# Two-layer graph network on one core: slot table from bf16 digits, and a reordered transition between the layers

### What is the reference?

```python
# layer 0
h = relu(layernorm(x))
o = h @ W_self + b_self
for r in range(3):
    agg = segment_sum(h[src] * (edge_type == r)[:, None], dst, 10000)
    o += relu((h + agg) @ W1[r] + b1[r]) @ W2[r] + b2[r]
x = x + o
# layer 1
h = relu(layernorm(x))
# edges and self loops, norm = dinv[src] * dinv[dst]
agg = segment_sum((h @ W_gcn)[src] * norm[:, None], dst, 10000) + b_gcn
x = x + agg @ W_dense + b_dense
```

### Which lines change?

In the head, the table's values are written as three bf16 digits (source row divided by 128, the remainder, and the column less 256) and the picks are bf16 too; the table puts them together again. Splitting W_self into its low part comes after the table, that of the first W1 is cut into chunks around the statistics of the first gathered rows. The one-hot of node groups is made after step seven instead of step nine. In the transition, the row tiles lie in other buffers and are cleared after the last `z_done`; the rectification of the tail's middle tile goes from ScalarE to VectorE; the stores of the tail wait for all three tiles; later loads are reordered. In layer 1, the additions alternate with the low parts chunk by chunk, and TensorE waits for each chunk of its first product instead of for all four.

```diff
+            xr1 = tiles_of("xr", D, F32R)
+            sb("relation_1_rest1", [128, D], F32, layer1)
+            turned1 = [sb("turned1_0", [128, KC, BN], F32, layer1)]
             x1 = tiles_of("x", D, F32)
-            sb("relation_1_rest1", [128, D], F32, layer1)
-            turned1 = [sb(f"turned1_{i}", [128, KC, BN], F32, layer1) for i in range(2)]
-            tiles1 = list(zip(x1, tiles_of("xr", D, F32R), tiles_of("select", BN, F32R)))
             index1 = [sb(f"index1_{i}", [128, 1], I32, layer1) for i in range(TILES)]
+            sb("line_rest1", [128, 80], F32, layer1)
+            tiles1 = list(zip(x1, xr1, tiles_of("select", BN, F32R)))
+            turned1.append(sb("turned1_1", [128, KC, BN], F32, layer1))
...
-            pairs = sb("pairs", [EP, 2, W, EJ], F32, at)
+            digits = sb("digits", [EP, 3, W, EJ], BF16, at)
...
-                pick = sb("pick", [EP, EJ, 2, SLOTS], F32, at)
+                pick = sb("pick", [EP, EJ, 2, SLOTS], BF16, at)
...
+        def low_chunks(dve, i, start, stop):
+            _, whole, hi, lo = weights[i]
+            dve.wait_ge(w_high, i + 1)
+            for k in range(start, stop):
+                step = dve.tensor_tensor(lo[:, k, :], whole[:, k, :], hi[:, k, :].bitcast(F32), ALU.subtract)
+            if stop == KC:
+                step.then_inc(w_low, 1)
...
                     load1(0, 0)
+                    sp.wait_ge(outs.ready, J * NB + len(TAIL))
                     for j, k in enumerate(TAIL):
-                        sp.wait_ge(outs.ready, J * NB + j + 1)
                         sp.dma_start(tail_rows(normed, j), h[0:k, j, :]).then_inc(normed_out, 16)
...
-                    store_turned(NB - 1, turned_last)
-                    sp.wait_ge(fused_up, KC)
-                    for i in range(2, RES):
-                        load1(i, i)
                     sp.wait_ge(added1, KC)
                     load_turned1(2, 0)
+                    sp.wait_ge(fused_up, KC)
+                    load1(2, 2)
+                    store_turned(NB - 1, turned_last)
+                    for i in range(3, RES):
+                        load1(i, i)
...
-                    pool.wait_ge(c_done, J * (STEPS * NB + 2))
+                    pool.wait_ge(z_done, STEPS * NB)
...
-                            outs.relu_on_scalar(act, b, h, res, range(len(TAIL)))
+                            outs.relu_on_scalar(act, b, h, res, (0, 2))
...
                         hidden(b, 7)
+                        if head:
+                            one_hot(hot_q, iota_q, NB * J, qidx).then_inc(hots_ready, 1)
...
                             transposed(b + 1, 0)
-                            if head:
-                                one_hot(hot_q, iota_q, NB * J, qidx).then_inc(hots_ready, 1)
-                            else:
+                            if not head:
...
-                        for c in range(KC):
+
+                        def add_own(c):
...
+                        add_own(0)
                         for c in range(KC):
+                            if c < KC - 1:
+                                add_own(c + 1)
                             dve.wait_ge(u_high, KC * b + c + 1)
...
                         step(dve.tensor_scalar(empty[:, :], p_slots[:, 0:W], 0.0, ABSENT, ALU.is_equal, ALU.mult))
-                        step(dve.scalar_tensor_tensor(to_src, p_slots[:, 0:W], -1.0, empty[:, :], ALU.add, ALU.add))
-                        return dve.tensor_scalar(to_col, p_slots[:, W:2 * W], -1.0, None, ALU.add)
+                        step(dve.scalar_tensor_tensor(base[:, :], p_slots[:, 0:W], 128.0, empty[:, :], ALU.mult, ALU.add))
+                        step(dve.scalar_tensor_tensor(to_src, p_slots[:, W:2 * W], -128.0, base[:, :], ALU.add, ALU.add))
+                        return dve.scalar_tensor_tensor(to_col, p_slots[:, 2 * W:3 * W], BN / 2, empty[:, :], ALU.add, ALU.add)
...
+                    floor_div(src_hi, rank, srcf, 128, 127 / 2)
+                    fma(src_lo, src_hi, -128.0, srcf)
...
-                    for i, value in enumerate((srcf, col)):
+                    for i, (value, plus) in enumerate(((src_hi, 1.0), (src_lo, 0.0), (col, -BN / 2))):
                         link(dve.scalar_tensor_tensor(
-                            pairs[:, i, :, :], value[:, :].unsqueeze(1).to_broadcast([EP, W, EJ]), 1.0,
-                            hot[:, :, :], ALU.add, ALU.mult))
+                            digits[:, i, :, :], value[:, :].unsqueeze(1).to_broadcast([EP, W, EJ]),
+                            plus, hot[:, :, :], ALU.add, ALU.mult))
...
-                    low_part(dve, 0)
                     table(1, slots, link).then_inc(slots_ready, 1)
                     dve.sem_inc(evacuated, 1)
+                    low_part(dve, 0)
...
-                    low_part(dve, 1)
+                    low_chunks(dve, 1, 0, 1)
                     stats(0)
+                    low_chunks(dve, 1, 1, 3)
                     rows.split_on_vector(dve, 0)
+                    low_chunks(dve, 1, 3, KC)
...
                     body(NB - 1, False)
+                    dve.wait_ge(outs.norm_ready, NB)
+                    dve.tensor_scalar(h[:, 1, :], res[:, 1, :], outs.scale[:, 1:2], outs.shift[:, 1:2], ALU.mult, ALU.add)\
+                        .then_inc(last_scaled, 1)
+                    dve.wait_ge(last_scaled, 1)
+                    dve.tensor_scalar(h[:, 1, :], h[:, 1, :], 0.0, None, ALU.max).then_inc(outs.ready, 1)
...
                         for k in range(KC):
+                            if j == 0:
+                                pe.wait_ge(u_ready, KC * b + k + 1)
...
                     def body1(b, turn, i, left):
-                        pe.wait_ge(u_ready, KC * (b + 1))
                         multiply(b, i, 0)
...
-                            mm = pe.matmul(p_slots[:, 0:2 * W], pick[:, i, :, :].rearrange("p a s -> p (a s)"),
-                                           pairs[:, :, :, i].rearrange("p a w -> p (a w)"),
+                            mm = pe.matmul(p_slots, pick[:, i, :, :].rearrange("p a s -> p (a s)"),
+                                           digits[:, :, :, i].rearrange("p a w -> p (a w)"),
```

More of the change, by code:

```diff
@@ L123, in build_program @@
             sb("relation_0_w1", [128, KC, D], F32, at)
-            pairs = sb("pairs", [EP, 2, W, EJ], F32, at)
+            digits = sb("digits", [EP, 3, W, EJ], BF16, at)
             hot = sb("hot", [EP, W, EJ], BF16, at)
             more_slots = sb("more_slots", [128, 2, W], I32, at)
-            empty = sb("empty", [128, W], F32, at)
+            empty, base = sb("empty", [128, W], F32, at), sb("base", [128, W], F32, at)
             iota_s = sb("iota_s", [EP, SLOTS], F32, at)
@@ L425, in build_program @@
                 sb("before_xr", [128, D + 8], F32, at)
-                srcf, dstf, typef, blk, col, bucket = (
-                    sb(n, [EP, EJ], F32, at) for n in ("srcf", "dstf", "typef", "blk", "col", "bucket"))
+                srcf, dstf, typef, blk, col, bucket, src_hi, src_lo = (
+                    sb(n, [EP, EJ], F32, at) for n in ("srcf", "dstf", "typef", "blk", "col", "bucket", "src_hi", "src_lo"))
                 ints, iota_w = sb("ints", [EP, 3, EJ], I32, at), sb("iota_w", [EP, W], F32, at)
@@ L446, in build_program @@
             u_bank = [*sum_bank, *hid_bank]
-            p_rank, p_cols, p_count, p_slots = (out_bank[i][:, k:k + n] for i, k, n in ((0, 0, W), (1, 0, 64), (0, 64, W), (1, 128, 2 * W)))
+            p_rank, p_cols, p_count, p_slots = (out_bank[i][:, k:k + n] for i, k, n in ((0, 0, W), (1, 0, 64), (0, 64, W), (1, 128, 3 * W)))
             p_bias, p_fuse, p_deg = hid_bank, out_bank[2:], sum_bank[0]
@@ L473, in build_program @@
             res_in, stored, finished = sem("res_in"), sem("stored"), sem("finished")
-            last_biased = sem("last_biased")
+            last_biased, last_scaled = sem("last_biased"), sem("last_scaled")
             normed_out, turned_made, turned_out = sem("normed_out"), sem("turned_made"), sem("turned_out")
@@ L632, in store_rounds @@
                             with pool.Fori(0, rounds) as k:
-                                pool.wait_ge(slots_out, 4 * (k + 1))
+                                pool.wait_ge(slots_out, 5 * (k + 1))
                                 pool.dma_start(slots_dram[k], more_slots[:, :, :]).then_inc(slots_stored, 16)
@@ L926, in turn_normed @@
                         for j in nodes_of:
-                            dve.wait_ge(outs.ready, J * (b + 1) + min(j + 1, nodes))
+                            dve.wait_ge(outs.ready, J * (b + 1) + (j + 1 if nodes == J else nodes))
                             dve.transpose(to[:, :, j, :], rows[:, j, :].rearrange("p (k i) -> p k i", i=SQ))\
@@ L1194, in _ @@
                         with dve.Fori(0, rounds) as k:
-                            inner = Chain(dve, slots_out, 4 * k).link
+                            inner = Chain(dve, slots_out, 5 * k).link
```

### What did one profiled run look like?

One profiled execution on the slowest core, in us unless ns is written; L12 is line 12 of the kernel. 1 busy time (PEld: TensorE's weight loads), 2 busy tenths in 40 slices (PEclk: granted clock), 3 DMA queues, 4 the chain that ended last, 5 costly groups with the idle time before them and its releaser, 6 DMA issues.

```text
span 1907.4 us, 26764 instructions
## 1 busy us (share of the span) xinstructions
PE 1872.8 (98%) x8276; PEld 1542.2 (81%) x8276; DVE 1457.7 (76%) x2932; ACT 793.4 (42%) x1348; POOL 383.5 (20%) x429
## 2 busy tenths in 40 slices
PE   7999999999999999999999999999999999899999
PEld 5778888888888888888888888888888887688887
DVE  7777787877868778687786777867778685788886
ACT  4525353353543534434344353453534544332322
POOL 1121120211202112021120211212212121322320
PEclk9999999999999999999999999999999999899999
DMA  5301230312303213032130321303213034777775
GB/s 184 120 26 52 74 106 19 113 64 61 113 13 114 74 52 117 8 114 73 53 117 8 115 74 51 117 8 117 81 48 103 20 105 155 243 270 269 267 276 185
DMA packets 130659, 199.36 MB, mean 105 GB/s; under 512 B 8859, under 2 KB 49835, under 8 KB 130256
## 3 DMA queue, kind: packets, MB, share of 16 engines
q1 hardware_dynamic: 120870, 177.45, 27.9%
q0 software_dynamic: 9600, 20.51, 3.4%
q10 hardware_dynamic: 42, 0.02, 0.0%
HBM read 125.45 MB, written 83.46 MB: 110 GB/s over the span
## 4 chain that ended last, share of the span: by engine, by line
PE 92%; DVE 5%; ACT 1%; issue 1%; DMA 0%; SPq 0%; DVEq 0%; POOL 0%; POOLq 0%; ACTq 0%
PE out_bank L283 18%; PE out_bank L284 18%; PE out_bank L285 18%; PE hid_bank L283 11%; PE hid_bank L285 10%; PE hid_bank L284 10%; PE sum_bank L1240 3%; PE sum_bank L1375 1%; PE hid_bank L1375 1%; DVE ht L920 1%; PE out_bank L1404 1%; DVE hid_lo L958 0%; ACT hid_bank L761 0%; DMA h<-in_x 0%; DVE sum_bank L945 0%
## 5 line engine op out<-in xcount | busy, mean ns | idle before, releaser
L283 PE MATMUL hid_bank<-g_hi,w_hi 128*128 128x512 f32 (+1 forms) x960 | 368.9, 384 | 1.4 <-DVE g_lo L950 0.7
L283 PE MATMUL out_bank<-w_hi,hid_hi 128*128 128x512 f32 x936 | 366.3, 391 | 3.6 <-DVE hid_lo L958 3.3
L284 PE MATMUL hid_bank<-g_lo,w_hi 128*128 128x512 f32 (+1 forms) x960 | 368.7, 384 | 0.0
L285 PE MATMUL hid_bank<-g_hi,w_lo 128*128 128x512 f32 (+1 forms) x960 | 368.6, 384 | 0.0
L285 PE MATMUL out_bank<-w_hi,hid_lo 128*128 128x512 f32 x936 | 364.8, 390 | 0.0
L284 PE MATMUL out_bank<-w_lo,hid_hi 128*128 128x512 f32 x936 | 364.8, 390 | 0.0
L958 DVE TENSOR_TENSOR hid_lo<-hid_bank,hid_hi 128x512 fp32r<-128x512 f32 x236 | 161.8, 686 | 206.7 <-ACT hid_hi L765 165.0
L761 ACT ACTIVATE hid_bank<-hid_bank,b_col 128x512 f32<-128x512 f32 x240 | 157.0, 654 | 204.9 <-PE hid_bank L285 204.4
L755 ACT ACTIVATE g_hi<-sum_bank 128x512 fp32r<-128x512 f32 x240 | 141.4, 599 | 229.4 <-DVE sum_bank L945 229.4
L920 DVE STREAM_TRANSPOSE ht<-h 32x512 f32<-32x512 f32 x304 | 213.4, 702 | 4.5
L283 PEld LDWEIGHTS out_bank<-w_hi,hid_hi 128*128 128x128 f32 x936 | 176.1, 188 | 44.7 <-DVE hid_lo L958 6.6
(11 more groups left out here) (201 smaller groups left out, 2587.6 us busy)
## 6 DMA issues: line engine op xcount, KB each, us to landing
turned<-turned SPq DMA_DIRECT2D x20, 1024.0 KB, 8.9
h<-in_x SPq DMA_DIRECT2D x19, 1024.0 KB, 5.2
res<-in_x SPq DMA_DIRECT2D x19, 1024.0 KB, 5.2
normed<-hn SPq DMA_DIRECT2D x19, 1024.0 KB, 4.3
mid<-res SPq DMA_DIRECT2D x19, 1024.0 KB, 4.4
turned<-turned SPq DMA_DIRECT2D x76, 256.0 KB, 3.9
res<-mid SPq DMA_DIRECT2D x19, 1024.0 KB, 5.6
out<-res SPq DMA_DIRECT2D x19, 1024.0 KB, 12.2
```

Of the source, the lines that this page charges most:

```text
L283: pe.matmul(bank, s_hi, m_hi, start=start, stop=False)
L284: pe.matmul(bank, s_hi, m_lo, start=False, stop=False)
L285: return pe.matmul(bank, s_lo, m_hi, start=False, stop=stop)
```

### How fast was the old version?

| what | value |
|---|---|
| median of 3 runs | 1910.02 us (1907.01 to 1910.07) |
| the profiled execution's own time | 1908.85 us |
| its span | 1907.4 us |
| mean granted TensorE clock | 0.995 |
| TensorE matmul busy | 1872.8 us (98%) |
| VectorE busy | 1457.7 us (76%) |
| ScalarE busy | 793.4 us (42%) |
| GpSimd busy | 383.5 us (20%) |
| chain that ended last, share of TensorE | 92% |
| chain that ended last, share of VectorE | 5% |

### Did it help?

About level: a run takes 0.49% less time than it did.

The changed kernel takes 1900.24 us (median of 6 runs, 1899.26 to 1901.26) against 1909.39 us before (median of 6, 1907.01 to 1910.74): a ratio of 0.9951, 95% interval 0.994 to 0.9963. The profiled execution took 1899.57 us, its span is 1898.1 us.

What follows compares the result with a forecast made beforehand. TensorE is busy for 98% of the span, so time can come out only where it waits or clocks low. Head 5.5, one-hot 1.5, alternation 3 and gap 0.7 sum to 10.7 us, so 1899 us; range 1894 to 1905.

Steps and rivals of the forecast that it cites:

- Head: Slot product in block 0's head: bf16 passes keep up with the picks, table ready some 5.6 us earlier; counted 5.5 us.
- The colder engine and the low parts behind the table: Head: weights' low parts fill VectorE's wait, products before the first aggregation start colder; within the head's 5.5 us.
- One-hot: Node groups' one-hot moves ahead of the degrees product, which waits 2.7 us; VectorE's next hidden step later; counted 1.5 us.
- Alternation: Transition to layer 1: first low part ready near 1633.8, TensorE works while the other chunks come; 3 us.
- Clearing and shared rectification: Transition: earlier clearing and a rectification shared by two engines shorten the 3.26 us gap by about 0.7 us.

Runs made afterwards that it cites:

- TensorE kept busy: The changed kernel plus seven products of 192 columns, which nobody reads, on TensorE just ahead of the slot product; 1901.51 us, ratio 0.9962.

### Why was the prediction right in sum and wrong in a step?

The forecast was 1899 us with a range of 1894 to 1905; the kernel takes 1900.24 us. The main cause of the 9.2 us gained is two parts of the change. With the float32 head of before put back alone the kernel took 1904.9 us, 4.7 us longer; with the alternation of additions and low parts taken out alone it took 1904.0 us, 3.8 us longer. Together these are 8.5 us. Set against another kernel that has both parts (the changed one with seven extra products in the head, 1901.5 us), they are 3.4 and 2.5 us, so each size is known to about 1.3 us.

- **Head, forecast 5.5 us.** The step that failed is the estimate that a bf16 pass of 180 columns takes 0.12 to 0.18 us, so that the product keeps up with the picks and ends near 27 us. It took 0.33 us, and the product ended at 30.9 us, only 2.1 us earlier than before. I had started from a pass of 60 columns whose values lie 40 bytes apart, as those of the new product do. It took 0.12 us, about 2 ns a value; at that price 180 values are 0.36 us, and I took half of that or less. With TensorE kept busy ahead of the product so that its clock stood at 1.00 up to 28 us and at 0.50 after it, a pass took the same 0.33 us throughout; with the values laid side by side it took at most 0.14 us at a clock of 0.50. So the layout sets the pass here, not the clock, and not the number of passes, which was 20 in all of these. The Trainium skill (Advanced Engine Details and Errata, SBUF Cachelines) says that accesses which go to another line of 16 bytes each time are penalised. Steps of 40 bytes do that, and the runs agree: 0.33 us against 0.14.
- **The head gained 3.4 to 4.7 us all the same**, near the forecast by luck, because a term was left out: what the clock cost in the kernel before. There TensorE waited 3.6 us ahead of the first aggregation, and its next products ran at a clock of 0.60, 11 passes from 44 to 48 us. With the old head put back it was 10 passes at 0.50; the changed kernel makes 17 at 1.00. Between the old head and the new one (with TensorE kept busy), the earlier table gives 1.1 us at the first aggregation, and the clock another 2.1 us by the second; by block 1 they are 3.7 us apart. Part of the table's lead of 2.15 us at the gather's issue was lost as GpSimd took 2.32 instead of 1.26 us to issue it. It did so in all six profiles in which VectorE's large subtraction for W_self comes behind the table and runs at that time, but that this is the reason was not tried.
- **The colder engine and the low parts behind the table.** The forecast also said that the low parts would fill VectorE's wait for the first gathered rows and that the products before the first aggregation would start on a colder engine. Both came: VectorE idles only 0.42 us ahead of these rows, and from 32 to 36 us the clock is 0.50. What the forecast did not see is that VectorE now stands idle 3.57 us ahead of the table, and that the first products with W_self start later, at 35.29 instead of 34.49 us. In the changed kernel none of this holds up the first aggregation, since TensorE still waits 0.7 us for the gathered rows behind those products.
- **One-hot, forecast 1.5 us.** The 2.7 us wait went, but TensorE now waits 2.1 us for VectorE's hidden low parts instead. With the one-hot put back after step nine the kernel took 1902.2 us, 2.0 us more than the changed kernel and 0.7 more than that with the extra products. The forecast had allowed for a later hidden step, and that came; the size is open, 0.6 us by the waits and up to 2.0 us by the times.
- **Alternation, forecast 3 us: right.** The first low part was forecast 2.2 us after the first addition and came after 2.05 us. Against the kernel without alternation, TensorE in the kernel with the extra products starts the first product of layer 1 3.2 us earlier and goes on to the next block 3.8 us earlier; the whole takes 2.5 us less there, and 3.8 us less in the changed kernel. Without it TensorE stands 4.1 us and then makes the first product at a clock of 0.57 to 0.58 (1632 to 1640 us); with it, in the kernel with the extra products, the clock is 0.87 and then 1.00 (1628 to 1636 us), in the changed kernel's own profile 0.59 and then 0.98.
- **Clearing and shared rectification, forecast 0.7 us: wrong.** The gap ahead of the first aggregation of layer 1 is 3.1 us instead of 3.26. Clearing could give nothing: in the kernel before it had ended 4.8 us before the gather that needs it, now 13.6 us, since the gather waits for the stored rows. With the rectification of before put back, and each row tile stored as soon as it is ready, the gather came 4.9 us after the tail's shift instead of 5.6: the three stores, now all issued after the last tile, begin to be issued 0.7 us later and end 0.3 us later, so nothing is left of what the second engine saves; the rest of the 0.7 us is not accounted for. The new order of the later loads was not taken out alone; what it gives is not shown.

### What carries over to other kernels?

Before a product is priced by a narrower type, look at the step between the values that TensorE reads: find two rows of the trace with values side by side and apart, and price by those; and if the layout is turned, price the writer too, for the cost may only move (here 3.4 us less on TensorE, 12.2 us more on VectorE). A wait ahead of a long run of products costs more than itself when the clock falls behind it (here 2.1 us more by the second aggregation), and splitting the wait into chunks, with work between, can save both. Clear or fetch earlier only where the trace shows that the consumer waits for that and not for another transfer.

### What did the runs show of the hardware that was not expected?

- bf16 values 40 bytes apart cost TensorE about 1.8 ns each at a granted clock of 1.00 and of 0.50 alike (0.33 us for 180), against at most 0.8 ns side by side at 0.50 (0.14 us).
- VectorE wrote 1,200 bf16 values in 1.41 us where they lay side by side, and in 5.43 to 5.53 us with a step of 360 bytes.
- The same wait ahead of the same products may or may not be followed by a lower clock. At the end of layer 0 TensorE waits 2.1 us for a low part in all profiles; afterwards the changed kernel's ran at 1.00 and made 20 passes in 5 us, that with TensorE kept busy ran at 0.67 and made 13. Their windows, in this order:

```profile
1598.00:1603.00 5.00, 4.47 (x20) 3.71 (x21) 3.79 (x4) 3.36 (x2) 4.59 (x10) 1.00 0.96 336
```

```profile
1600.00:1605.00 5.00, 4.53 (x13) 3.63 (x14) 2.75 (x3) 3.29 (x2) 4.53 (x10) 0.67 0.95 340
```

Behind the wait in block 0 the two differ in the same way (1.00 against 0.74 from 108 to 112 us). At these two places the lead of the changed kernel's one profile draws away from that of the kernel with TensorE kept busy, by 1.4 us up to block 0 and by 2.1 us at the last block, where both have the same code; the timed medians, 1900.2 and 1901.5 us, differ by less than that. Where the clock fared differently, a lead read from one profile is therefore uncertain by some 2 us.
